# Straight-line attention items, layer-norm vectors folded into the projection weights, and the split of the maxima moved to GpSimd

## The edit

The projections no longer compute statistics of `xn` a second time: the second reciprocal deviation comes from the first norm's variance, and GpSimd makes `hn` in one multiplication of `xn` by it. Gain and bias go into the weights once, ahead of the first product: TensorE multiplies the bias vector by the weights, and VectorE adds the product to the biases and scales the weight rows by the gain. In attention all 32 items are straight code on every engine. VectorE finds the negated largest of an item, goes on with four row groups of the next item (with a second buffer of maxima), and then transposes; GpSimd makes the high and low parts in between, and its older work on rows is placed between the items.

```diff
                 def scale(c):
-                    pool.wait_ge(hn_raw, c + 1)
-                    pool.tensor_tensor(HN[c % 2][:, :, :], HN[c % 2][:, :, :],
-                                       G[:, :].unsqueeze(1).to_broadcast([P, TG, C]), ALU.mult).then_inc(hn_mul, 1)
-                    pool.wait_ge(hn_mul, c + 1)
-                    pool.tensor_tensor(HN[c % 2][:, :, :], HN[c % 2][:, :, :],
-                                       B[:, :].unsqueeze(1).to_broadcast([P, TG, C]), ALU.add).then_inc(hn_done, 1)
+                    pool.wait_ge(r2_done, c + 1)
+                    if c >= 2:
+                        pool.wait_ge(h_turned, KC * (c - 1))
+                    pool.tensor_tensor(HN[c % 2][:, :, :], X[c % RX][:, :, :],
+                                       R2[:, c * TG:(c + 1) * TG].unsqueeze(2).to_broadcast([P, TG, C]), ALU.mult
+                                       ).then_inc(hn_done, 1)
...
-                pool.wait_ge(w_in, 16 * 8)
                 scale(0)
                 scale(1)
+                pool.wait_ge(w_ready, 1)
...
+                def bias_through_weights():
+                    pe.wait_ge(w_in, 16 * 8)
+                    for r in range(4):
+                        qk, k = divmod(r, KC)
+                        for kk in range(KC):
+                            pe.matmul(pQ[0][:, r:r + 1], WQK[:, qk, kk, k * P:(k + 1) * P], B[:, kk:kk + 1],
+                                      start=(kk == 0), stop=(kk == KC - 1))
+                    pe.wait_ge(b_wide, 1)
+                    for kk in range(KC):
+                        mm = pe.matmul(pV[0][:, 0:C], BB[:, kk, :], WV[:, kk, :], start=(kk == 0), stop=(kk == KC - 1))
+                    mm.then_inc(b_ps, 1)
+
+                bias_through_weights()
                 pe.wait_ge(id_ready, 2)
                 turn(0)
-                pe.wait_ge(w_in, 16 * 8)
+                pe.wait_ge(w_ready, 1)
...
+                def first_norm(c):
+                    mv = mv1[:, c * TG:(c + 1) * TG, :]
+                    dve.wait_ge(x_in[c % RX], 16 * (c // RX + 1))
                     for t in range(TG):
                         chain.mark(dve.bn_stats(ST[:, t, :], X[c % RX][:, t, :]))
                     chain.join()
@@ -404,27 +419,32 @@
                     chain.join()
                     dve.tensor_scalar(V[:, :], mv[:, :, 1], EPS, None, ALU.add).then_inc(var_ready, 1)
 
-                def normalise(c, n, dst, done):
-                    mv, r = moments(c, n)
-                    rstd_steps(dve, chain, V[:, :], ROOT[:, :], r[:, :], TMP[:, :], var_ready, root_ready, 2 * c + n + 1)
+                def second_norm(c):
+                    mv, r = mv1[:, c * TG:(c + 1) * TG, :], rstd1[:, c * TG:(c + 1) * TG]
+                    rstd_steps(dve, chain, V[:, :], ROOT[:, :], r, TMP[:, :], var_ready, root_ready, 2 * c + 1)
                     for t in range(TG):
-                        ins = dve.tensor_scalar(dst[:, t, :], X[c % RX][:, t, :], mv[:, t, 0:1], r[:, t:t + 1],
+                        ins = dve.tensor_scalar(X[c % RX][:, t, :], X[c % RX][:, t, :], mv[:, t, 0:1], r[:, t:t + 1],
                                                 ALU.subtract, ALU.mult)
-                    ins.then_inc(done, 1)
-
-                def first_norm(c):
-                    dve.wait_ge(x_in[c % RX], 16 * (c // RX + 1))
-                    variance(c, 0)
-
-                def second_norm(c):
-                    normalise(c, 0, X[c % RX], xn_done)
+                    ins.then_inc(xn_done, 1)
+                    chain.step(dve.tensor_tensor(TMP[:, :], r, r, ALU.mult))
+                    chain.step(dve.tensor_tensor(TMP[:, :], TMP[:, :], mv[:, :, 1], ALU.mult))
+                    dve.tensor_scalar(V[:, :], TMP[:, :], EPS, None, ALU.add).then_inc(var_ready, 1)
+
+                def scaled_rows(c):
+                    r = R2[:, c * TG:(c + 1) * TG]
+                    rstd_steps(dve, chain, V[:, :], ROOT[:, :], r, TMP[:, :], var_ready, root_ready, 2 * c + 2)
                     dve.wait_ge(xn_done, c + 1)
-                    variance(c, 1)
-
-                def scaled_rows(c):
-                    if c >= 2:
-                        dve.wait_ge(h_turned, KC * (c - 1))
-                    normalise(c, 1, HN[c % 2], hn_raw)
+                    dve.sem_inc(r2_done, 1)
+
+                def fold():
+                    dve.wait_ge(b_ps, 1)
+                    bq = BQK[:, :, :].rearrange("p a k -> p (a k)")
+                    dve.tensor_tensor(bq, pQ[0][:, 0:2 * KC], bq, ALU.add)
+                    dve.tensor_tensor(BV[:, :], pV[0][:, 0:C], BV[:, :], ALU.add)
+                    for k in range(KC):
+                        dve.tensor_scalar(WQK[:, :, k, :], WQK[:, :, k, :], G[:, k:k + 1], None, ALU.mult)
+                        ins = dve.tensor_scalar(WV[:, k, :], WV[:, k, :], G[:, k:k + 1], None, ALU.mult)
+                    ins.then_inc(w_ready, 1)
 
...
-                for c in range(2):
-                    first_norm(c)
-                    second_norm(c)
-                    scaled_rows(c)
+                first_norm(0)
+                second_norm(0)
+                scaled_rows(0)
+                dve.wait_ge(w_in, 16 * 8)
+                for k in range(KC):
+                    ins = dve.tensor_copy(BB[:, k, :], B[:, k:k + 1].to_broadcast([P, P]))
+                ins.then_inc(b_wide, 1)
+                first_norm(1)
+                fold()
+                second_norm(1)
+                scaled_rows(1)
                 copy_turned(0)
...
         def bodies(eng, body):
 
-            if NI > RING:
-                with eng.Fori(0, NI // RING - 1) as i:
-                    for s in range(RING):
-                        body(i, s, 9)
-            for s in range(RING):
-                body(NI // RING - 1, s, RING - 1 - s)
+            for n in range(NI):
+                body(n // RING, n % RING, NI - 1 - n)
...
-                for c in range(NCH):
+                def split(n):
+
+                    pool.wait_ge(m_found, 2 * n + 1)
+                    if n >= 1:
+                        pool.wait_ge(m_turned, n)
+                    pool.tensor_copy(MS[:, 0, :], MN[:, :]).then_inc(m_found, 1)
+                    pool.wait_ge(m_found, 2 * n + 2)
+                    pool.tensor_tensor(MS[:, 1, :], MN[:, :], MS[:, 0, :].bitcast(F32), ALU.subtract
+                                       ).then_inc(m_split, 1)
+
+                def rows_in(c):
                     pool.wait_ge(pv_done, (3 * c + 2) * KT)
...
+                split(0)
+                for n in range(NI - 1):
+                    split(n + 1)
+                    if n % 3 == 1 and n // 3 < NCH:
+                        rows_in(n // 3)
...
                 def maxima(i, s, n0, n1):
                     for n in range(n0, n1):
                         pair, qt, part, h = order(n)
+                        if n == 0 and i * RING + s >= 2:
+                            dve.wait_ge(m_found, 2 * (i * RING + s) - 3)
                         col = ((h * PAIRS + pair) * QT + qt) * QC + part
                         for e, a, width in blocks(n):
                             dve.wait_ge(x_ps, i * (RING * NRED) + (s * NRED + e + 1))
-                            dve.tensor_reduce(MX[:, col, a:a + 1], pX[bank(s, e)][:, 0:width], AX.X, ALU.max
+                            dve.tensor_reduce(MX[s % 2][:, col, a:a + 1], pX[bank(s, e)][:, 0:width], AX.X, ALU.max
                                               ).then_inc(x_max, 1)
 
-                def split(i, s):
-
-                    chain.at(i * (RING * 2) + (s * 2 + 1))
+                def largest(i, s):
+
                     dve.wait_ge(x_max, i * (RING * NRED) + (s + 1) * NRED)
-                    chain.step(dve.tensor_reduce(MN[:, :], MX[:, :, :].rearrange("p (x a) b -> p x (a b)", a=QC),
-                                                 AX.X, ALU.max, negate=True))
-                    chain.step(dve.tensor_copy(MS[:, 0, :], MN[:, :]))
-                    dve.tensor_tensor(MS[:, 1, :], MN[:, :], MS[:, 0, :].bitcast(F32), ALU.subtract
-                                      ).then_inc(m_split, 1)
+                    if i * RING + s >= 1:
+                        dve.wait_ge(m_split, i * RING + s)
+                    dve.tensor_reduce(MN[:, :], MX[s % 2][:, :, :].rearrange("p (x a) b -> p x (a b)", a=QC),
+                                      AX.X, ALU.max, negate=True).then_inc(m_found, 1)
 
                 def turned(i, s):
                     dve.wait_ge(m_split, i * RING + (s + 1))
@@ -803,17 +843,21 @@
                     dve.transpose(MT[s % 2][:, :], MS[:, :, :].bitcast(F32).rearrange("p a x -> p (a x)")).then_inc(m_turned, 1)
 
                 maxima(0, 0, 0, NSM)
-                split(0, 0)
+                largest(0, 0)
+                maxima(0, 1, 0, SM_KT)
                 turned(0, 0)
-                maxima(0, 1, 0, LEAD)
+                maxima(0, 1, SM_KT, LEAD)
 
```

(49 more changed lines are left out.)

## What the kernel has to compute

```python
xn = layernorm(x)                               # no gain, no bias
hn = layernorm(xn) * ln1_g + ln1_b              # 256 channels
q, k, v = hn @ wq + bq, hn @ wk + bk, hn @ wv + bv
scores = q @ k.T / sqrt(16)                     # 16 heads, 2048 x 2048 each
o = softmax(scores) @ v
x + mamba(xn) + ffn(xn, o)
```

## The kernel as it stood

| | before |
|---|---|
| median of three runs | 3190.84 us |
| profiled execution, its time | 3200.37 us |
| profiled execution, span | 3198.6 us |
| busy TensorE / VectorE / ScalarE / GpSimd | 90 / 82 / 55 / 32 % of the span |
| attn_mx reductions on VectorE | 2560, 1306.1 us busy, 576 ns each |
| granted TensorE clock, mean | 0.944 |

### Profiler output for the unedited kernel

One profiled execution on the slowest core, in us unless ns is written; L12 is line 12 of the kernel. 1 busy time (PEld: TensorE's weight loads), 2 busy tenths in 40 slices (PEclk: granted clock), 3 DMA queues, 4 the chain that ended last, 5 costly groups with the idle time before them and its releaser, 6 DMA issues. The chain is left out here.

```text
span 3198.6 us, 44648 instructions
## 1 busy us (share of the span) xinstructions
PE 2882.5 (90%) x13148; PEld 1469.5 (46%) x13148; DVE 2607.0 (82%) x4226; ACT 1757.1 (55%) x2146; POOL 1014.1 (32%) x596
## 2 busy tenths in 40 slices
PE   5868999999999766999999999999999998859998
PEld 3523344344344233444444444444444442648887
DVE  8819999999999995898989989999999993642222
ACT  3435675675675630576767767676767777111111
POOL 3515666666666653010110101101010000344443
PEclk9889999999999885899989999999999999769999
DMA  7731442442442408355553555445554420656663
GB/s 205 183 110 54 114 114 89 123 113 82 125 112 74 118 33 107 52 75 64 84 80 49 77 72 84 68 63 76 71 85 58 63 30 29 104 131 199 199 215 104
DMA packets 212686, 310.71 MB, mean 97 GB/s; under 512 B 114109, under 2 KB 154710, under 8 KB 197996
## 3 DMA queue, kind: packets, MB, share of 16 engines
q1 hardware_dynamic: 195052, 260.22, 39.9%
q0 software_dynamic: 17408, 47.65, 6.2%
HBM read 237.34 MB, written 53.36 MB: 91 GB/s over the span
## 5 line engine op out<-in xcount | busy, mean ns | idle before, releaser
L786 DVE TENSOR_REDUCE attn_mx<-attn_pX 128x1 f32<-128x512 f32 (+1 forms) x2560 | 1306.1, 576 | 109.0 <-PE attn_pX L691 68.2
L762 ACT ACTIVATE attn_pr<-attn_pS 128x1024 f32<-128x1024 f32 x1024 | 992.1, 1021 | 485.4 <-PE attn_pS L703 484.9
L691 PE MATMUL attn_pX<-attn_ks,attn_qs 48*128 48x512 f32 (+1 forms) x2560 | 904.1, 430 | 47.8 <-DMA attn_vs<-v_d 25.1
L691 PEld LDWEIGHTS attn_pX<-attn_ks,attn_qs 48*128 48x128 f32 x2560 | 448.7, 191 | 675.5 <-DVE attn_mx L786 579.8
L1422 DVE TENSOR_TENSOR_SCAN mamba_h<-mamba_pA,mamba_hs,mamba_db 128x512 f32<-128x512 f32 x512 | 616.7, 1264 | 9.1 <-ACT mamba_pA L1129 8.9
L703 PE MATMUL attn_pS<-attn_qs,attn_ks 50*128 50x512 f32 x2048 | 594.4, 450 | 23.0 <-issue 19.5
L1025 POOL TENSOR_TENSOR mamba_db<-mamba_bq,mamba_u 128x2048 f32<-128x2048 f32 x128 | 582.3, 4549 | 60.3 <-DVE mamba_u L1383 60.3
L1291 PE MATMUL mamba_pY<-mamba_g,mamba_ident 128*128 128x512 f32 x1024 | 501.9, 636 | 105.9 <-DVE mamba_g L1433 105.7
L713 PE MATMUL attn_pO<-attn_pr,attn_vs 128*17 128x512 f32 x4096 | 550.8, 610 | 0.8 <-ACT attn_pr L762 0.7
L1129 ACT ACTIVATE mamba_pA<-mamba_dt,held_an 128x512 f32<-128x512 f32 x512 | 351.9, 690 | 289.9 <-DVE mamba_h L1422 283.8
L1291 PEld LDWEIGHTS mamba_pY<-mamba_g,mamba_ident 128*128 128x128 f32 x1024 | 195.7, 200 | 401.6 <-issue 206.0
(11 more groups left out here) (206 smaller groups left out, 2034.0 us busy)
## 6 DMA issues: line engine op xcount, KB each, us to landing
mamba_bq<-bc_d SPq DMA_DIRECT2D x64, 1024.0 KB, 5.2
attn_ks<-parts_d SPq DMA_DIRECT2D x192, 256.0 KB, 9.6
exp_w<-in_w SPq DMA_DIRECT2D x46, 1024.0 KB, 5.6
attn_vs<-v_d SPq DMA_DIRECT2D x32, 544.0 KB, 15.8
parts_d<-proj_qp SPq DMA_DIRECT2D x32, 512.0 KB, 4.0
attn_qs<-parts_d SPq DMA_DIRECT2D x192, 64.0 KB, 8.2
oraw_d<-attn_oe SPq DMA_DIRECT2D x32, 256.0 KB, 2.1
mamba_dt<-mamba_e POOLq DMA_DIRECT2D x14, 512.0 KB, 7.8
```

Source lines behind the costliest of these rows:

```text
L691: pe.matmul(pX[bank(s, e)][:, 0:width], QS[slot][rows, pair, qt * P:(qt + 1) * P], KS[slot][rows, pair, keys:keys + width], start=True, st ...
L762: act.activation(PR[2 * (kt % 2) + pair][:, :, :], pS[pair][:, :, :], ACT.Exp, scale=HD ** -0.5).then_inc(p_sb, 1)
L786: dve.tensor_reduce(MX[:, col, a:a + 1], pX[bank(s, e)][:, 0:width], AX.X, ALU.max).then_inc(x_max, 1)
```

## On the chip

Run time went down by 2.6%.

The changed kernel takes 3108.53 us in the median of four executions, the kernel before 3189.81 us beside it; the ratio is 0.9743, with a 95% interval of 0.9719 to 0.9767. That is 2.57% or, on 3190 us, 82 us (74 to 90). One of its four executions ran in a slow state (4709.68 us at a mean granted clock of 0.772) and is left out of the ratio; the other three took 3105.43 to 3110.30 us, with a median of 3106.76 us. The traced execution has a span of 3105.0 us. The trace of the kernel before (3198.6 us) is of an execution of 3200.37 us, 10 us above its median, so differences between the two traces come out larger than between the medians.

A forecast was written before the change was run, and what follows sets the result against it. VectorE was taken to set the pace in attention and projections. Gains of 14 us (moved parts), 38 us (loop) and 20 us (projections) sum to 72 us, giving 3118 us, 8 times in 10 between 3096 and 3140.

The forecast's parts named there:

- VectorE sets the pace of the attention: Attention: VectorE's 80 back-to-back reductions take 42.17 us an item, and the next item's begin 43.09 us after its own.
- Moving the two parts to GpSimd gives 0.45 us an item, 14 us: Attention: GpSimd takes the two parts and their waits from VectorE, saving 0.45 us an item, 14 us over 31 items.
- The loop costs 38 us: Attention: TensorE's six loop returns make VectorE wait 45.5 us in all; straight code should give back 38 us.
- Projections: 20 us of some 40: Projections: less VectorE work could save some 40 us over later chunks; stores and TensorE near their limit leave 20.
- Routing and experts unchanged: Routing and experts: the stage after attention should not change.
- The way to the other side: Attention: straight code brought in slowly stops some 6 us at 28 items, adds 168 us, ending near 3285; slower: 0.04.

## Review

### Why the prediction was right, and where its terms were off

The main cause of the measured gain is that the attention of all four engines left the hardware loop: with that alone the kernel took 3160.55 us beside 3198.40 us, a ratio of 0.9873, which is half of the whole gain of 2.57%. The new projections and the moved parts of the maxima make up the rest. The forecast of 3118 us was 9.5 us above the measured 3108.53 us, 72 us of gain against 82 us (74 to 90) by the ratio. Each of its three terms came out a little small, and none lies outside what was measured for it; what caused the stops was read too narrowly.

- **VectorE sets the pace of the attention.** Right. The time from one search for an item's largest to the next fell from 43.1 us to 42.4 us, and the kernel followed.
- **Moving the two parts to GpSimd gives 0.45 us an item, 14 us.** About right: putting them back on VectorE in the changed kernel made it 17.5 us slower (8 to 27), and in the traces 30 items took 15.6 us longer, 0.52 us each. After the move the next reductions start 0.20 us after the search starts, and the transpose, put five reductions later, costs 0.12 us. Three items of four save 0.65 us, the fourth 0.2 us, since it meets a wait of 0.37 us for TensorE's scores.
- **The loop costs 38 us.** The size was right: all engines out of the loop alone gave 40 us (35 to 46). The reading of it was short. The prediction named TensorE, which stood on its own issue six times. With TensorE alone out of the loop the kernel gained 6 us (ratio 0.9982, 0.9964 to 1.0001), and in the traced execution VectorE stood 2.3 to 2.5 us on its own issue at four of the same six places; with TensorE alone in the loop it gained nothing (0.9999). TensorE's return is enough to stop the others, and without it the returns of the others stop the work too; a trace shows only the wait that ended last.
- **A part of that cost is the clock.** The prediction counted VectorE's waits behind each stop without a name for them. After the first stop, of some 3.5 us, TensorE's granted clock was 0.50 for 10 us, its lower level, after 1.00 before it; VectorE's first wait there was 3.46 us and the three behind it 1.49, 1.58 and 1.58 us, 4.65 us of them at the lower clock.
- **Projections: 20 us of some 40, since the stores and TensorE come near the limit.** The reason was borne out: from 80 to 100 us the mean busy share of the DMA engines rose from 0.72 to 1.06 and TensorE's busy time from 16.60 to 19.29 us of 20. The 20 us fit the kernel's time, 21 us (13 to 30) with the new projections alone and 24 us (16 to 32) where they were added to straight attention. They were too small for the phase itself, which ended 32.8 us earlier in the changed kernel and 31.6 and 28.5 us earlier in these two. With the new projections alone, the looped attention took 14.1 us longer in the traced execution; why was not isolated, so that the term met that kernel's time was partly luck. And a cost that the prediction did not count was TensorE's wait for hn: 24.2 us before, 0.3 us in the changed kernel. A second pass of GpSimd per chunk, with VectorE's own work left light, brought 10.6 us of it back, and the phase ended at 155.5 us in place of 141.0 us.
- **Routing and experts unchanged.** No line of them changed. The two traces differ there by 6.7 us, but the traced executions of eight kernels, these two and those of the six experiments, lie between 480.4 and 491.5 us without any change of that code, so nothing is read from it. It is one reason why the spans differ by 93.6 us and the medians by 81 us.
- **The way to the other side, that straight code stops for its own instructions at each item,** did not come. With all engines straight, the items follow at 43.0 us, and the packets that bring instructions became fewer. The pages of the kernel before and of that run have, in their part on DMA queues (packets, MB, share):

```profile
q8 instruction: 122, 2.00, 0.3%
q14 instruction: 104, 0.85, 0.1%
```

```profile
q8 instruction: 100, 1.64, 0.2%
q14 instruction: 87, 0.71, 0.1%
```

The first row fell with TensorE out of the loop alone, the second with the others out of it alone. So the loop did not keep its instructions: with it, more was loaded than with straight code. This is what the Trainium skill says on the page "Runtime: NRT & Kernel Launch", section "Instruction fetch mechanics": loading runs ahead in sequence, and a taken branch to a target that isn't held "forces a DMA fetch of the target page before execution can continue". The extra packets and the stops of 2.3 to 3.6 us agree with it; that the stop is this load and not another part of the return was not shown by itself.

### What to carry to other kernels

Before a loop is kept, look for waits on "issue" at its returns. Here, with four engines in lockstep, the items with a return took 4.6 to 9.7 us longer than the others: the stop, and behind it TensorE at its lower clock. Try all engines at once, since a trial with one engine can say nothing about the whole: here one alone gave 6 us (0 to 11) and all four 40 us. And a short chain on the engine that sets the pace can go to an idle engine if a few units of the next work are put between its ends; here that took 0.52 us from an item of 43.0 us.

### What the runs showed of the hardware

- Stops of several engines hide each other: TensorE out of the loop alone gave 6 us (0 to 11), the other three alone 0 us (-5 to 6), all four 40 us (35 to 46).
- GpSimd's passes hold VectorE: operations of VectorE on 128x4, 0.16 to 0.17 us elsewhere, took 1.65 and 2.21 us and ended within 0.03 us of the pass beside them. The Trainium skill, "SBUF — State Buffer", section "SBUF: two separate sides", describes a shared pair of ports that a GpSimd operation, or a VectorE operation with two SBUF inputs or in a mode that uses two ports, takes for a whole instruction while the other "fully blocks"; these rows agree. The reductions from PSUM in the attention were not held so: with GpSimd busy 10.02 us of 100 on its row work (1900 to 2000 us before), VectorE was busy 96.4 us, as in the stretch from 2500 to 2600 us with GpSimd idle (96.5 us).
